# Expert router with its weight as the stationary operand, in four column groups

### Which function is being tuned?

```python
x = hidden_states.reshape(-1, 256)        # 1,024 tokens, after the layer norm
router_logits = x @ w_gate                # (1024, 8)
probs = jax.nn.softmax(router_logits, axis=-1)
topk_w, topk_ids = jax.lax.top_k(probs, 2)
topk_w = topk_w / jnp.sum(topk_w, axis=-1, keepdims=True)
combine = jnp.sum(topk_w[..., None] * jax.nn.one_hot(topk_ids, 8), axis=1)
gu = jnp.einsum('th,ehf->etf', x, w_gate_up)      # 8 experts, 2 x 128 wide
eo = jnp.einsum('eti,eih->eth', silu_and_mul(gu), w_down)
routed = jnp.einsum('te,eth->th', combine, eo)
shared = silu_and_mul(x @ w_sh_gate_up) @ w_sh_down   # 512 wide
```

### Which lines change?

The router's weight is padded from 8 to 32 columns and becomes the stationary operand. Each batch of tokens moves past it as 256 columns and writes its logits, turned (experts on partitions), to its own 32 partitions of bank 6. VectorE copies this bank to SBUF, two transposes turn it back into bank 4, and `route` reads it there. In TensorE's order, up of unit 2 now stands ahead of the router, and down of unit 0 between the router and the two transposes.

```diff
--- before.py
+++ after.py
@@ -155,7 +155,7 @@
         "kr_T": np.concatenate([keys[:, :, 0], np.zeros_like(keys[:, :, 0]), keys[:, :, 1]], axis=2),
         "kc_kv": g["L1_xattn_w_kc_kv"].transpose(1, 0, 2),
         "wo_T": g["L1_xattn_Wo"].reshape(D, H2, K2).transpose(2, 1, 0),
-        "e_gate": tiles(g["L1_ffn_w_gate"]),
+        "e_gate": tiles(np.pad(g["L1_ffn_w_gate"], ((0, 0), (0, 32 - E6)))),
         "e_gu": g["L1_ffn_w_gate_up"].reshape(E6, KT, P, 2 * I6).transpose(2, 1, 0, 3),
         "e_sgu": tiles(g["L1_ffn_w_sh_gate_up"]),
         "e_dn": g["L1_ffn_w_down"].transpose(1, 0, 2),
@@ -367,7 +367,8 @@
         LNB = [bank[n] for n in (2, 2, 6, 7)]
 
 
-        e_gate = sb("e_gate", [P, KT, E6])
+        e_gate = sb("e_gate", [P, KT, 32])
+        e_lT = sb("e_lT", [P, S])
         e_rev = sb("e_rev", [P, E6])
         e_gu = big[:, 0:4096].rearrange("p (k e f) -> p k e f", k=KT, e=E6)
         e_sgu = big[:, 4096:6144].rearrange("p (k f) -> p k f", k=KT)
@@ -381,7 +382,8 @@
         EG = [b[:, :].rearrange("p (g t) -> p g t", g=2) for b in bank[0:2]]
         EY = [b[:, :].rearrange("p (t d) -> p t d", t=TB) for b in bank[2:4]]
         ES = bank[4:6]
-        EL = bank[6][:, 0:NT * E6].rearrange("p (t e) -> p t e", t=NT)
+        ER = bank[6][:, 0:S]
+        EL = bank[4][:, 0:S].rearrange("p (t g e) -> p g t e", t=TB, g=B)[:, :, :, 0:E6]
 
 
         with ExitStack() as early:
@@ -544,6 +546,8 @@
         lf_mm = sem("lf_mm")
         lf_read = sem("lf_read")
         er_mm = sem("er_mm")
+        er_lT = sem("er_lT")
+        er_tr = sem("er_tr")
         er_sub = sem("er_sub")
         er_exp = sem("er_exp")
         e_hi = sem("e_hi")
@@ -1208,9 +1212,12 @@
                 wide = [P, NT, E6]
                 lg, ex, p, one1, one2, sc = [e_r[:, n] for n in range(6)]
                 mx, sm, rc, b1, b2, mi = [e_s[:, n, :] for n in range(6)]
-                v.wait_ge(er_mm, 1)
-                link(nc.vector.tensor_reduce(mx, EL, AX_X, ALU.max))
-                nc.vector.tensor_tensor(lg, EL, mx.unsqueeze(2).broadcast_to(wide), ALU.subtract).then_inc(er_sub, 1)
+                by_batch = [P, B, TB, E6]
+                v.wait_ge(er_tr, 1)
+                link(nc.vector.tensor_reduce(mx.rearrange("p (b t) -> p b t", b=B), EL, AX_X, ALU.max))
+                nc.vector.tensor_tensor(lg.rearrange("p (b t) e -> p b t e", b=B), EL,
+                                        mx.rearrange("p (b t) -> p b t", b=B).unsqueeze(3).broadcast_to(by_batch),
+                                        ALU.subtract).then_inc(er_sub, 1)
                 v.wait_ge(er_exp, 1)
                 link(nc.vector.tensor_reduce(sm, ex, AX_X, ALU.add))
                 link(nc.vector.reciprocal(rc, sm))
@@ -1274,6 +1281,8 @@
                         gated_lo(0, 0)
                         gated_unit(b, 1)
                         gated_lo(1, 1)
+                        v.wait_ge(er_mm, 1)
+                        nc.vector.tensor_copy(e_lT[:, :], ER).then_inc(er_lT, 1)
                         route()
                     if 2 <= u < E6 + 2:
                         add_expert(b, u - 2, after or u > 2)
@@ -2214,13 +2223,19 @@
 
                         expert_down(b - 1, UNITS + u - 2, True)
 
+            pe.wait_ge(lf_read, NT)
+            expert_up(0, 2, False)
             pe.wait_ge(ln_ht, 6 * B)
-            pe.wait_ge(lf_read, NT)
-            for t in range(NT):
-                for k in range(KT):
-                    ins = mm(EL[:, t, :], HT[:, k, t * P:t * P + P], e_gate[:, k, :], start=(k == 0), stop=(k == KT - 1))
+            for k in range(KT):
+                for b in range(B):
+                    ins = mm(ER[32 * b:32 * b + 32, :], e_gate[:, k, :], HT[:, k, b * S:b * S + S], start=(k == 0), stop=(k == KT - 1))
             ins.then_inc(er_mm, 1)
-            moe(0, False, 2)
+            expert_down(0, 0, False)
+            pe.wait_ge(er_lT, 1)
+            for t in range(TB):
+                ins = nc.tensor.transpose(bank[4][:, t * P:t * P + P], e_lT[:, t * P:t * P + P], ident[:, :])
+            ins.then_inc(er_tr, 1)
+            moe(0, False, 3)
             with nc.tensor.Fori(1, B) as b:
                 moe(b, True)
             for u in (UNITS - 2, UNITS - 1):
```

### Where does the old version spend its time?

One profiled execution on the slowest core, in us unless ns is written; L12 is line 12 of the kernel. 1 busy time (PEld: TensorE's weight loads), 2 busy tenths in 40 slices (PEclk: granted clock), 3 DMA queues, 4 the chain that ended last, 5 costly groups with the idle time before them and its releaser, 6 DMA issues.

```text
span 1042.0 us, 17501 instructions
## 1 busy us (share of the span) xinstructions
PE 955.0 (92%) x5716; PEld 757.3 (73%) x5716; DVE 632.7 (61%) x1723; ACT 516.6 (50%) x1746; POOL 406.3 (39%) x353
## 2 busy tenths in 40 slices
PE   5899999999998997889989999879999999899998
PEld 3778878788786874667756665557777777688998
DVE  7666666666665135233255666667666664379997
ACT  3555556555554001232257657336666665335664
POOL 4232322324231001000055447557666654255664
PEclk9999999999999997688999999989999999989999
DMA  5210111101104106100000000000020101000000
GB/s 154 89 46 31 35 48 35 48 28 35 48 8 142 47 1 216 42 1 1 1 1 1 2 1 2 0 1 1 2 80 3 41 1 41 1 1 1 12 10 20
DMA packets 12153, 33.24 MB, mean 32 GB/s; under 512 B 2680, under 2 KB 7800, under 8 KB 11136
## 3 DMA queue, kind: packets, MB, share of 16 engines
q1 hardware_dynamic: 12096, 32.50, 9.3%
HBM read 31.45 MB, written 1.05 MB: 31 GB/s over the span
## 4 chain that ended last, share of the span: by engine, by line
PE 73%; DVE 15%; ACT 6%; issue 3%; POOL 2%; DVEq 0%; DMA 0%; ACTq 0%; POOLq 0%
PE bank L1686 12%; PE bank L2141 6%; PE bank L2047 6%; PE bank L1803 5%; PE bank L2082 4%; PE bank L2203 3%; PE bank L1721 3%; PE bank L2117 3%; PE bank L2106 3%; PE bank L1697 3%; PE bank L2095 3%; PE bank L1709 3%; PE bank L1928 2%; PE bank L2127 2%; PE bank L1991 2%
## 5 line engine op out<-in xcount | busy, mean ns | idle before, releaser
L668 POOL TENSOR_TENSOR norm<-norm,half 128x16 f32<-128x16 f32 x16 | 46.4, 2901 | 213.3 <-DVE norm L859 213.3
L1686 PE MATMUL bank<-W_hi,H_hi 128*128 128x512 f32 x256 | 111.2, 435 | 1.1 <-issue 1.1
L903 DVE TENSOR_TENSOR work<-bank,work 128x256 f32<-128x256 f32 x128 | 54.0, 422 | 93.9 <-ACT work L1357 86.9
L1686 PE MATMUL bank<-W_hi,H_lo 128*128 128x512 f32 x256 | 102.0, 398 | 0.0
L1686 PE MATMUL bank<-W_lo,H_hi 128*128 128x512 f32 x256 | 101.5, 396 | 0.0
L640 POOL TENSOR_TENSOR ln_r<-ln_var,half 128x2 f32<-128x2 f32 x24 | 16.7, 698 | 206.8 <-DVE ln_var L809 206.6
L1357 ACT ACTIVATE work<-bank 128x128 f32<-128x128 f32 x128 | 35.3, 276 | 116.6 <-PE bank L1686 116.5
L744 POOL TENSOR_TENSOR work<-work,l_rc 128x512 f32<-128x512 f32 x64 | 65.4, 1045 | 67.1 <-DVE l_rc L1146 67.1
L706 POOL TENSOR_TENSOR work<-work,a_rc 128x512 f32<-128x512 f32 x64 | 65.2, 1040 | 53.4 <-DVE a_rc L1079 53.2
L774 POOL TENSOR_TENSOR U_lo<-big,U_hi 128x256 fp32r<-128x256 f32 x96 | 70.2, 752 | 38.4 <-ACT U_hi L1599 38.4
L1554 ACT ACTIVATE work<-bank,l_nm 128x256 f32<-128x256 f32 x128 | 58.9, 472 | 49.5 <-DVE l_nm L1140 49.2
(11 more groups left out here) (237 smaller groups left out, 2681.7 us busy)
## 6 DMA issues: line engine op xcount, KB each, us to landing
HN<-in_w_head SPq DMA_DIRECT2D x15, 512.0 KB, 3.1
work<-in_qkv_b SPq DMA_DIRECT2D x16, 192.0 KB, 3.1
o_w<-in_o_w SPq DMA_DIRECT2D x1, 2048.0 KB, 7.9
o_w<-in_wo_T SPq DMA_DIRECT2D x1, 2048.0 KB, 12.6
big<-in_wq SPq DMA_DIRECT2D x1, 2048.0 KB, 18.4
big<-in_e_gu SPq DMA_DIRECT2D x1, 2048.0 KB, 9.0
work<-in_wkc SPq DMA_DIRECT2D x1, 1536.0 KB, 8.1
X<-in_x SPq DMA_DIRECT2D x4, 256.0 KB, 4.4
```

The costliest lines, as they stand in the source:

```text
L668: nc.gpsimd.tensor_tensor(norm[:, 1, :], norm[:, 0, :], half[:, :], ALU.pow).then_inc(ss_pow, 1)
L903: nc.vector.tensor_tensor(qk_tok[:, t % 4, :], PJ[t % 3][:, 0:2 * D0], qkv_b[:, j, 0:2 * D0], ALU.add)
L1686: ins = mm(PJ[t % 3][:, :], x_part[:, k, cols], w_part[:, j, k, :], start=(k == 0 and m == 0), stop=(k == KT - 1 and m == 2))
```

### How long did it take before?

| what | value |
|---|---|
| median of 3 runs | 1041.69 us (1038.86 to 1041.93) |
| the profiled execution | 1043.87 us; its span in the trace 1042.0 us |
| granted clock of TensorE, mean of the span | 0.961 of full speed |
| busy: PE, PEld | 955.0 us (92%), 757.3 us (73%) |
| busy: DVE, ACT, POOL | 632.7 us (61%), 516.6 us (50%), 406.3 us (39%) |
| chain that ended last | PE 73%, DVE 15%, ACT 6%, issue 3%, POOL 2% |
| a VectorE operation that reads 128x256 float32 from a bank (L903) | 422 ns |

### Did it help?

Change in run time: +0.42%.

The changed kernel took 1045.05 us (median of 20 runs, 1040.05 to 1050.15), the kernel before 1041.88 us (20 runs, 1034.27 to 1045.09). The ratio is 1.0042, with a 95% interval of 1.0023 to 1.0061: slower by 4.4 us, with 2.4 to 6.4 us inside the interval. (The ratio rests on all runs and is not that of the two medians, which are 3.2 us apart.) Single executions of either kernel lie up to 11 us apart, so the two profiled spans (1042.0 and 1042.5 us) can't be compared with each other. The turn itself stands anywhere from 917.78 to 924.63 us in the six traces whose work ahead of it is the same, which is more than the whole effect.

The account below looks back on a forecast made before the run. Where the change acts, the chain from the logits was taken as the limit, not TensorE. Logits 4.2 us late at low clock (1.9 at full), plus 0 to 2 us for gap and clock, led to 1045.8 us, range 1041.8 to 1049.5.

Parts of the forecast that it names:

- the wait for GpSimd: Ahead of up of unit 2, TensorE waits from 925.3 to 930.4 us for GpSimd's low part of the weights.
- the sum up to the logits: From up of unit 2 through router, copy and transposes: logits at 936.8 us against 932.6 at low clock, 4.2 us late.
- the same work behind the restart: Everything behind TensorE's restart at unit 4 is the same work, so the delay stays.
- the clock: In the router's stage: logits 4.2 us late at low clock, 1.9 at full; longer low clock and another gap, 0 to 2.
- the dear case: The router's stage at the low clock: logits at 936.8 us, 4.2 us late, against 1.9 us late at full clock.
- the next gap: Unit 3's weights, waiting for the exponential, come later, giving TensorE another gap; together with a longer low clock, 0 to 2 us.

### Why was the prediction right?

**Forecast: slower by 4.1 us, to 1045.8 us. Measured: slower by 4.4 us (2.4 to 6.4), 1045.05 us.** The main cause is the place of unit 2's gate and up products ahead of the router. They need the low part of their weights, which GpSimd delivers 5.8 us after the turn (the transposes of the last layer-norm batch on TensorE, from which times are counted here) in either kernel. TensorE takes its work in program order, so the router, the routing chain on VectorE and the gating behind it all wait. With the old router and this order alone the kernel was 5.1 us slower (ratio 1.0049, 1.0019 to 1.0078), and TensorE's restart after the routing came 4.43 us late. With the turned router and the old order the time was that of before (ratio 0.9999, 0.9970 to 1.0029), and the restart was 0.24 us early. The restart is the start of unit 4's gate and up products, the first that must wait for a unit gated with the routing's result.

**Step: the wait for GpSimd.** The prediction had TensorE idle from the end of the turn until the low part is there, some 5 us. The trace has 5.29 us, where 0.68 us stood before, and this step was right. Making GpSimd 4.66 us later still moved the restart by 4.26 us in the new order; in the old order the same extra work moved it by 1.1 us, since it ran beside the routing. The Trainium skill says in its page "PSUM — Partial Sum Buffer", section "Engine vs sequencer instructions", that matmuls start and complete in program order; the traces agree, for the router's last operand was ready at 921.37 us (the copy to `HT` after the turn) and it ran only at 928.87.

**Step: the sum up to the logits.** Forecast was 4.2 us late at the half clock, by these pieces: unit 2's products 2.7 us, router 2.2, then 1.5 for copy, transposes and unit 0's down product until the logits are back. Measured were 2.83 us, 1.94 us and 1.8 us, and the routing started 12.47 us after the turn instead of 8.03: 4.4 us late. The routing chain then took 0.2 us less, which leaves 4.22 us at the restart. The errors of the pieces partly cancel, and with single executions 11 us apart and an interval of 2.4 to 6.4 us, a forecast this near the measured median is in part luck; the mechanism is not.

**Step: the same work behind the restart.** The prediction carried the delay to the end unchanged. It did not quite stay so: from the restart to the end the trace before has 101.2 us and the trace after 102.0. The 0.8 us go with the turned router, not with the order: 102.0 us with the turned router alone, 101.3 with the order alone, and 102.0 in both other traces with the turned router. (With the old router in the old order and more work for GpSimd it is 100.5 us, but there the restart did not wait for VectorE.) The same 804 products are recorded there, with the same waits of TensorE; those at full clock follow one another every 0.120 us instead of every 0.119. Why is not known, and no run asked. With the 4.22 us at the restart this makes 5.0 us between the two traces, inside the timed interval.

**Step: the clock.** Whether it would be half or full was left open between 1.9 and 4.2 us. The granted clock of the changed kernel was 0.50 from 922 to 932 us, so the dear case came. In the forecast the half clock was to last somewhat longer and cost up to 2 us more. It lasted longer: the clock rose while unit 0's down product ended, and fell again at the end of the next gap (2.97 us), so that unit 3's products ran at the lower level too (window, length, TensorE busy, granted clock, DMA share, GB/s):

```profile
936.12:938.12 2.00, 2.00 (x11) 0.50 0.00 0
```

In the kernel before the clock was full from 936.5 us on, 12 us after the turn; in the changed one for good only from 938.9 on, 19 us after it. This cost nothing up to the restart, since TensorE still waited 1.09 us for VectorE there, and by then the clock was full.

**Step: the next gap.** The prediction expected unit 3's weights to come late too, behind the exponential. They did: 2.97 us of idle time on TensorE. This cost nothing, because the restart of unit 4 waits for VectorE in any case.

**What the shorter router was worth.** It removed 4.8 us of TensorE's time (6.69 to 1.94, both almost wholly at half clock). In the old place none of it reached the restart beyond 0.24 us: the router was ready 4.8 us sooner, but VectorE, which gates two units first, copied the logits only 6.8 us after the turn, and the routing started at 8.00 us, against 8.03. With the old router VectorE had waited 1.14 us for it; that was all there was to gain, and the copy and the transposes took 1.2. In the new place the routing does wait for the router, and there the turned one started it 0.2 us sooner than the old one (12.47 against 12.70 us after the turn). It was 2.1 us shorter (1.94 against 4.03), and paid most of that back in the 1.8 us between its end and the routing's first operation, where the old form took 0.04. This comparison does not favour the turned form: it ran at 0.50 of full clock and the old one, in that trace, at 0.90 in the mean. Had the old one taken the 6.69 us that it took in the kernel before, the turned one would have been some 2.9 us ahead, by my estimate (0.2 plus 6.69 less 4.03). The Trainium skill recommends this swap with column groups for a narrow moving operand ("TensorEngine Tiling (Array Packing)", section "When to Use Tiling"). The traces agree that it shortens TensorE's work, and show that in the old place nearly all of that work ran while the reader was busy with something else.

**What stays open.** With the weights of unit 2 made earlier in the changed kernel, the restart came 3.1 us sooner after the turn, and 1 us was lost ahead of it; the total time was no better (ratio to before 1.0042, 1.0020 to 1.0064). Its timed runs had a lower mean clock than its profiled one (0.959 against 0.970), and no trace shows where. Also open are the 0.8 us behind the restart that go with the turned router, and how long the old router takes in its new place in the long executions of that kernel (1049.6 us and over), of which no trace was kept.

### What carries over to other kernels?

Before moving a piece of work ahead on an engine that works in program order, look up when its last operand lands, and what stands behind it: filler belongs behind the start of a long chain on other engines, not ahead of it. A shorter operation is worth only what its reader would otherwise wait (1.14 us here, of 4.8 saved), less what the new form adds between it and its reader; look at what the reader's engine does until then. Where executions scatter by more than the effect, compare a stretch inside the traces, counted from the last event that both kernels share, and let the timed ratio confirm it.

### What had not been expected of the hardware

The same old router took 6.69 us in the kernel before, 6.18 us with GpSimd's extra work, and 4.03 us where it came behind unit 2's products. The difference is the granted clock, in the mean of the router's span 0.53 in the first and 0.90 in the third (0.50 for all of the first from 926.63 on, and 1.00 in the third from 927.78 on). My estimate of 7.2 us for the order alone had carried the 6.69 us over and so came out 2.8 us too high: the duration of a piece that ran at the half clock does not go with it to another place.

GpSimd's low part of one unit's weights took 2.57 us beside VectorE's own subtractions. It took 1.41 us with VectorE idle (930.33 in the kernel that makes the part four times in the new order; VectorE had nothing to do from 928.19 to 936.72), and the same 1.41 us (915.64 in the kernel with the earlier weights) beside small operations of the layer norm, two of which grew from 0.16 to 0.65 us in turn. So by my estimate 1.2 us of the wait ahead of unit 2 (2.57 less 1.41) come from GpSimd and VectorE working at the same time. The Trainium skill's page "SBUF — State Buffer", section "SBUF: two separate sides", says that a VectorE operation with two inputs in SBUF and a GpSimd operation that reads SBUF share a port pair, which one of them holds for a whole instruction; these durations fit that, and no run here tells it from another cause that acts only when both engines work.
